# One-hot of buckets kept in PSUM, and five transfers and orders outside the edge passes moved

## What was changed

Five pieces lie outside the edge passes. The transfers that zero the sums, degrees and lists move from ACT's queue in preparation to SyncE's queue in node pass one. The buffers of q split become permanent, and the wait for their stores moves from the end of node pass one to the start of edge pass one, on SyncE alone. In node pass two the hidden layer is computed in two halves of 320 columns where it was 128 and 512; PE's update of a chunk comes behind the turned row, and the first update ahead of the second chunk's hidden layer. The transfer of the loops row moves from the start of edge pass two into node pass two, after chunk 4's step. In edge pass one the one-hot is written to PSUM in float32, copied from there to SBUF in bfloat16 for PE, and multiplied into the values from PSUM; the count comes ahead of the ranks and shares their bank.

```diff
 prepare, scalar
-            act.wait_ge(s.zeros_ready, 1)
-            act.wait_ge(sm.x_in[NC - 1], 16)
-            act.dma_start(tiles(m.aggT[:, :]), over_tiles(m.zeros[:, 0:H], [P, NT, H])).then_inc(sm.zeroed, 16)
-            act.dma_start(tiles(m.degree[:, :]), over_tiles(m.zeros[0:2, 0:H], [2, NT, H])).then_inc(sm.zeroed, 16)
-            act.dma_start(tiles(m.lists[:, :].bitcast(F32)), over_tiles(m.zeros[0:3 * NB, 0:H], [3 * NB, LC // 2 // H, H])).then_inc(sm.zeroed, 16)
 node_pass_one, sync
+            sp.dma_start(tiles(m.aggT[:, :]), over_tiles(m.zeros[:, 0:H], [P, NT, H])).then_inc(sm.zeroed, 16)
+            sp.dma_start(tiles(m.degree[:, :]), over_tiles(m.zeros[0:2, 0:H], [2, NT, H])).then_inc(sm.zeroed, 16)
+            sp.dma_start(tiles(m.lists[:, :].bitcast(F32)), over_tiles(m.zeros[0:3 * NB, 0:H], [3 * NB, LC // 2 // H, H])).then_inc(sm.zeroed, 16)
             for k in range(NC):
...
-                sp.dma_start(chunk_rows(d.q_split, k), tiles(b.qs[u][:, :], 3 * H)).then_inc(s.qs_out[u], 16)
+                sp.dma_start(chunk_rows(d.q_split, k), tiles(m.qs[u][:, :], 3 * H)).then_inc(sm.q_out[u], 16)
             for u in range(2):
                 sp.wait_ge(s.p_out[u], 16 * NC // 2)
-                sp.wait_ge(s.qs_out[u], 16 * NC // 2)
 edges_one_fast
+def parts_stored(eng, sm):
+
+    for u in range(2):
+        eng.wait_ge(sm.q_out[u], 16 * NC // 2)
...
-    count_ps = ps[0:1, 5, 0:SUB * NB]
+    count_ps = ps[0:1, 4, 256:256 + SUB * NB]
+    iota_nb, hot_ps = ps[:, 5, 0:NB], ps[:, 5, 256:256 + SUB * NB]
...
+        parts_stored(sp, sm)
         turns(sp, G // 2, turn)
...
             hot = b.hot[u]
+            pe.matmul(count_ps, m.ones_col[:, :], hot[:, :], start=True, stop=True).then_inc(s.count_ps, 1)
             pe.matmul(rank_ps, m.later[:, :], hot[:, :], start=True, stop=False)
...
-            pe.matmul(count_ps, m.ones_col[:, :], hot[:, :], start=True, stop=True).then_inc(s.count_ps, 1)
...
         def bucket_hot(g, u):
 
-            wait(dve, s.count_ps, g - 1)
-            dve.tensor_tensor(tiles(b.hot[u][:, :], NB), wide(cols(m.bucket, g * SUB, SUB), [P, SUB, NB]),
-                              over_tiles(m.iota_25[:, :], [P, SUB, NB]), ALU.is_equal).then_inc(s.hot_ready, 1)
-            wait(dve, s.hot_ready, g + 1)
+            wait(dve, s.vals_hot, g)
+            dve.tensor_tensor(tiles(hot_ps, NB), wide(cols(m.bucket, g * SUB, SUB), [P, SUB, NB]),
+                              over_tiles(iota_nb, [P, SUB, NB]), ALU.is_equal).then_inc(s.hot_found, 1)
+            wait(dve, s.hot_found, g + 1)
+            wait(dve, s.rank_ps, g - 1)
+            dve.tensor_copy(b.hot[u][:, :], hot_ps).then_inc(s.hot_ready, 1)
             wait(dve, s.list_ps, 2 * (g - 1))
             dve.tensor_tensor(b.vals[u][:, :].rearrange("p (j k b) -> p j k b", k=3, b=NB),
-                              tiles(b.hot[u][:, :], NB).unsqueeze(2).broadcast_to([P, SUB, 3, NB]),
+                              tiles(hot_ps, NB).unsqueeze(2).broadcast_to([P, SUB, 3, NB]),
                               tiles(cols(m.vals3, g * 3 * SUB, 3 * SUB), 3).unsqueeze(3).broadcast_to([P, SUB, 3, NB]),
                               ALU.mult).then_inc(s.vals_hot, 1)
...
+        dve.tensor_copy(iota_nb, m.iota_n[:, 0:NB]).then_inc(s.placed, 1)
+        dve.wait_ge(s.placed, 1)
         transposed(0, 0, 0, 0, 0)
         bucket_hot(0, 0)
 node_pass_two
-        slices = [(512, CW - 512), (0, 512)]
+        HC = CW // 2
+        slices = [(0, 0), (512, HC)]
...
-            sp.wait_ge(s.loops_out, 16)
+                if k == 4:
+                    sp.wait_ge(s.loops_out, 16)
+                    sp.dma_start(tiles(l.loops[:, :], 1), d.loops_row[0:N].rearrange("(c p) o -> p c o", p=BH), allow_slow_non_contiguous=True).then_inc(s.loops_in, 16)
+            sp.wait_ge(s.loops_in, 16)
...
             for k in range(-2, NC + 3):
 
+                if k == -1:
+                    update(0)
                 if there(k - 3):
                     project(k - 3)
...
                 if there(k - 2):
                     transposes(k - 2)
-                if there(k + 1):
-                    update(k + 1)
                 if there(k - 3):
                     turn_row(k - 3)
+                if 0 < k + 1 < NC:
+                    update(k + 1)
...
 edges_two_fast
-        sp.dma_start(tiles(b.loops[:, :], 1), d.loops_row[0:N].rearrange("(c p) o -> p c o", p=BH), allow_slow_non_contiguous=True).then_inc(s.loops_in, 16)
         buckets(sp, bucket)
...
-        dve.wait_ge(s.loops_in, 16)
         buckets(dve, bucket)
```

More of the change, by code:

```diff
@@ L409, in node_pass_one @@
     with ExitStack() as ctx:
-        s = signals(nc, ctx, "n1", NORM + " normed relued h_kept hT_ps hT_moved pq_ps p_moved high rest mid low p_out*2 qs_out*2")
+        s = signals(nc, ctx, "n1", NORM + " normed relued h_kept hT_ps hT_moved pq_ps p_moved high rest mid low p_out*2")
         nb = norm_buffers(nc, ctx, "n1")
-        b = buffers(nc, ctx, "n1", h=([P, CW], F32, 2), p=([P, CW], F32, 2), rest=([P, CW], F32, 2), qs=([P, 3 * CW], BF16, 2))
+        b = buffers(nc, ctx, "n1", h=([P, CW], F32, 2), p=([P, CW], F32, 2), rest=([P, CW], F32, 2))
         hT_ps = ps[:, 0:2, :].rearrange("p b c -> p (b c)")
@@ L415, in node_pass_one @@
         q_ps = [tiles(pq[:, 0:2 * CW], 2 * H)[:, :, H:] for pq in pq_ps]
-        parts = [[tiles(b.qs[u][:, :], 3 * H)[:, :, n * H:(n + 1) * H] for n in range(3)] for u in range(2)]
+        parts = [[tiles(m.qs[u][:, :], 3 * H)[:, :, n * H:(n + 1) * H] for n in range(3)] for u in range(2)]
         block = ctx.enter_context(nc.Block())
@@ L501, in p_and_high @@
                 wait(act, s.p_moved, k + 1)
-                wait(act, s.qs_out[u], 16 * (k // 2))
+                wait(act, sm.q_out[u], 16 * (k // 2))
                 act.activation(parts[u][0], q_ps[u], ACT.Copy).then_inc(s.high, 1)
@@ L553, in _, with edges_one_fast @@
                     transposes(k + 2)
-def edges_one_fast(nc, d, m, ps, s, b):
+def parts_stored(eng, sm):
+    for u in range(2):
+        eng.wait_ge(sm.q_out[u], 16 * NC // 2)
+def edges_one_fast(nc, d, m, ps, sm, s, b):
     z_ps = [ps[:, 0, :], ps[:, 1, :]]
@@ L740, in pick @@
             wait(dve, s.picked, g)
+            wait(dve, s.hot_ready, g + 1)
             dve.tensor_tensor(b.product[:, :], rank_ps, b.hot[u][:, :], ALU.mult).then_inc(s.multiplied, 1)
@@ L860, with edges_one_general @@
            " acc_zeroed divided below powered out_ready out_done")
-def edges_one_general(nc, d, m, ps, s, b):
+def edges_one_general(nc, d, m, ps, sm, s, b):
     acc = d.acc
@@ L886, in tile @@
             scatter_tile(pool, s, b, t, acc)
+        parts_stored(pool, sm)
         pool.wait_ge(s.acc_zeroed, 16)
@@ L952, in branch, with edges_one @@
         block.vector(both(4))
-def edges_one(nc, d, m, ps):
+def edges_one(nc, d, m, ps, sm):
     with ExitStack() as ctx:
         s = signals(nc, ctx, "e1", "rel_in*2 attr_in*2 window_in*2 idx_ready gathered*2 z_ps agg_ps oneT_ready"
-                    " one_ready z_ready silu_ready deg_added agg_added passed ends_ready hot_ready vals_hot rank_ps count_ps multiplied picked"
+                    " one_ready z_ready silu_ready deg_added agg_added passed ends_ready placed hot_found hot_ready vals_hot rank_ps count_ps multiplied picked"
                     " counted advanced based slot_hot slot_near slot_far list_ps listed")
@@ L965, in edges_one @@
         bg = general_buffers(nc, ctx, "e1g", at_dst=([P, 3 * H], BF16), p_src=([P, H], F32), attr=([P, P], F32), z=([P, P], F32))
-        branch(nc, m, m.fits, edges_one_fast(nc, d, m, ps, s, b), edges_one_general(nc, d, m, ps, sg, bg))
+        branch(nc, m, m.fits, edges_one_fast(nc, d, m, ps, sm, s, b), edges_one_general(nc, d, m, ps, sm, sg, bg))
 def node_pass_two(nc, d, m, ps, l):
@@ L974, in node_pass_two @@
         s = signals(nc, ctx, "n2", "x_in*4 pre_ps mid_ready new_ps y_ready normed gammaed biased x1_ready x1_out*3 relued hT_ps hT_moved wh_ps wh_moved"
-                    " ws_out*3 row_ps row_moved row_out*2 loops_out padded split_ps split firsts first_ps located near ok_ready ok_ps judged factored scaled")
+                    " ws_out*3 row_ps row_moved row_out*2 loops_out loops_in padded split_ps split firsts first_ps located near ok_ready ok_ps judged factored scaled")
         sa = signals(nc, ctx, "n2a", "measured aggregated spread rooted shifted")
@@ L1046, in hidden @@
             def hidden(k):
-                for part, (c, n) in enumerate(slices):
+                for part, (to, c) in enumerate(slices):
                     wait(pe, s.mid_ready, 2 * (k - 1) + part + 1)
-                    at = slice(k * CW + c, k * CW + c + n)
-                    out = pre_ps[:, c:c + n]
+                    at = slice(k * CW + c, k * CW + c + HC)
+                    out = pre_ps[:, to:to + HC]
                     pe.matmul(out, m.u1[:, 0:H], m.hT[:, at], start=True, stop=False)
@@ L1123, in hidden @@
```

(18 more changed lines are left out.)

## What the kernel has to compute

```python
h = relu(layernorm(x))
# layer 1: a message for every edge, summed by target, then an update of the nodes
m = silu(concat(h[src], h[dst], edge_attr) @ W1 + b1) @ W2 + b2
agg = segment_sum(m, dst)
h_new = silu(concat(h, agg) @ U1 + ub1) @ U2 + ub2
x = x + layernorm(h + h_new) * gamma + beta
# layer 2: attention; row, col = src, dst
h = relu(layernorm(x)); Wh = h @ W
e = exp(-leaky_relu(Wh[src] @ a_src + Wh[dst] @ a_dst))
out = x + elu(segment_sum(e[:, None] * Wh[dst], src) / segment_sum(e, src)[:, None])
```

## The kernel as it stood

| what | us |
|---|---|
| median of 3 runs | 2002.73 (1998.62 to 2004.56) |
| the profiled execution, its own time | 2005.29 |
| its span | 2003.5 |
| busy: PE, PE weight loads, DVE, ACT, GpSimd | 1677.1, 1424.2, 1517.5, 1127.9, 1404.6 |
| preparation, to the first instruction of node pass one | 0 to 34.25 |
| first and last gather of edge pass one | 109.3, 1181.2 |
| first silu of node pass two, its last move of a row | 1198.34, 1307.69 |
| first gather of edge pass two | 1316.27 |
| store of q split in node pass one, issue to landing (median) | 3.0 |

### One profiled run, no edit

How to read it: one execution, slowest core, us unless ns; L and a number is a source line. 1 busy time by engine, 2 the same in 40 slices (tenths; PEclk the granted TensorE clock), 3 DMA queues, 4 the chain that set the end, 5 groups by cost and what they waited for, 6 DMA issues and landing times. The chain is left out here.

```text
span 2003.5 us, 51296 instructions
## 1 busy us (share of the span) xinstructions
PE 1677.1 (84%) x12732; PEld 1424.2 (71%) x12732; DVE 1517.5 (76%) x4297; ACT 1127.9 (56%) x2495; POOL 1404.6 (70%) x1434
## 2 busy tenths in 40 slices
PE   3968888888888887888788888749999998998997
PEld 2456666666676666666666655549898898988987
DVE  7657777777777777777777757728887887877886
ACT  2533444443444344344444435738898898988986
POOL 1467777777777777777777745747777777777774
PEclk9968889998988899899989888769999999999999
DMA  6454444444444444444444432346666656666663
GB/s 178 138 151 136 127 130 135 135 134 136 134 124 134 130 136 137 134 137 136 120 134 135 134 91 70 94 112 166 166 171 161 177 153 162 172 164 160 174 162 99
DMA packets 223122, 279.55 MB, mean 140 GB/s; under 512 B 66953, under 2 KB 174635, under 8 KB 223075
## 3 DMA queue, kind: packets, MB, share of 16 engines
q1 hardware_dynamic: 171769, 184.92, 32.2%
q0 software_dynamic: 43424, 90.09, 17.6%
q10 hardware_dynamic: 7883, 4.02, 0.8%
HBM read 256.56 MB, written 18.31 MB: 137 GB/s over the span
## 5 line engine op out<-in xcount | busy, mean ns | idle before, releaser
L588 POOL DMA_INDIRECT e_gathered<-p_table,e_idx x832 | 807.0, 970 | 282.7 <-issue 265.7
L1420 POOL DMA_INDIRECT all_hT<-w_table,e_idx x525 | 500.0, 952 | 174.1 <-issue 152.8
L1456 PE MATMUL ps<-all_hT,all_h 128*125 128x129 f32 x3300 | 416.0, 281 | 45.4 <-DVE all_h L1554 44.8
L1456 PEld LDWEIGHTS ps<-all_hT,all_h 128*125 128x125 f32 x3300 | 393.1, 193 | 62.4 <-DVE all_h L1554 57.9
L687 ACT ACTIVATE e_silu<-e_z 128x512 f32<-128x512 f32 x208 | 130.9, 629 | 518.3 <-DVE e_z L713 518.3
L1554 DVE SCALAR_TENSOR_TENSOR all_h<-all_iota,late_at_node,ps 128x250 f32<-128x250 f32 x800 | 324.8, 468 | 103.6 <-ACT ps L1500 101.7
L600 PE MATMUL ps<-e_one,e_silu 128*128 128x42 f32 x1664 | 231.5, 291 | 173.2 <-ACT e_silu L687 129.0
L646 PEld LDWEIGHTS ps<-all_w,e_attr 128*128 128x128 f32 x1664 | 312.3, 221 | 63.9 <-DMA e_attr<-in_attrT 15.1
L600 PEld LDWEIGHTS ps<-e_one,e_silu 128*128 128x128 f32 x1664 | 208.1, 196 | 209.7 <-ACT e_silu L687 151.6
L646 PE MATMUL ps<-all_w,e_attr 128*128 128x128 f32 x1664 | 336.8, 327 | 15.0 <-DMA e_window<-q_split 15.0
L1489 ACT ACTIVATE all_aggT<-e_s_src,all_hT 128x250 f32<-128x250 f32 x725 | 295.6, 490 | 49.3 <-DMA all_hT<-w_table,e_idx 42.8
(11 more groups left out here) (243 smaller groups left out, 2147.2 us busy)
## 6 DMA issues: line engine op xcount, KB each, us to landing
e_attr<-in_attrT SPq DMA_DIRECT2D x104, 512.0 KB
all_h<-w_table SPq DMA_DIRECT2D x150, 198.0 KB
e_window<-w_table SPq DMA_DIRECT2D x150, 198.0 KB
e_rel<-edge_rows SPq DMA_DIRECT2D x104, 252.0 KB
e_gathered<-p_table,e_idx POOLq DMA_INDIRECT x832
all_hT<-w_table,e_idx POOLq DMA_INDIRECT x525
e_window<-q_split SPq DMA_DIRECT2D x208, 31.5 KB
q_split<-n_qs SPq DMA_DIRECT2D x10, 480.0 KB, 3.0
```

The source lines that it names most:

```text
L588: pool.indirect_dma_start(b.gathered[u][:, j * H:(j + 1) * H], None, d.p_table[:, :], bass.IndirectOffsetOnAxis(ap=b.idx[u][:, j:j + 1], a ...
L1420: pool.indirect_dma_start(b.rows[a][:, t * WT:(t + 1) * WT], None, d.w_table[:, :], bass.IndirectOffsetOnAxis(ap=b.idx[a][:, t:t + 1], axi ...
L1456: ins = pe.matmul(sums_ps[u][:, h, :], b.hot[a % 2][:, t * BN + h * BH:t * BN + (h + 1) * BH], b.rows[a][:, t * WT:t * WT + AW], start=(a ...
```

## Measured

The kernel now needs 1.6% less time.

The changed kernel takes 1971.72 us (median of 4, 1967.32 to 1974.99) against 2003.64 us before (median of 4). The ratio is 0.9844, with a 95% interval of 0.9824 to 0.9864: 31 us less, 27 to 35.

The account below looks back on a forecast made before the run. GpSimd was taken to set the pace in both edge passes, with ACT almost full in node pass two. 15 + 7 + 2.5 + 6 + 8.5 = 39 us, not fully paid back, gave 1967 us, 8 times in 10 between 1953 and 1984.

Parts of the forecast that it names:

- The gathers set the pace of edge pass one: Edge pass one: 832 GpSimd gathers of 970 ns set the pace; some 22 us is lateness, 15 us of it removable.
- DVE's extra copy: Edge pass one: one more copy of about 0.3 us in each of 104 groups, about what DVE has to spare.
- The multiply as the cause: Edge pass one: gathers run long, 1.49 us, beside DVE's multiply of one-hot into values, both inputs in SBUF.
- The waits between stages at the start: Preparation: zeroing issued by SyncE, 7 us less; before edge pass one's first gather: q split's last store, 2.5 us less.
- Node pass two: Node pass two: ACT full but for two PE waits of about 0.6 us per chunk; with an earlier start, 6 us less.
- Edge pass two: Start of edge pass two: loops transfer blocks SyncE's queue and window loads; with it moved, ACT starts 8.5 us sooner.

## Review

### Why the prediction held in size and missed two of its steps

The main cause: of 31 us, about 15 come from the one-hot in PSUM and about 18 from the five moves. The kernel before with the one-hot in PSUM alone took 1988.28 us, with the five moves alone 1986.29, with both 1971.72, against 2003.6 to 2003.7 before. They add up because they lie in different stages that follow one another. The one-hot in PSUM helps because DVE's comparison that makes it then reads only one input from SBUF: GpSimd's gathers that start beside it are no longer held until just before it ends. Between 150 and 1150 us of the profile 84 gathers lost 14.6 us that way before; after, 74 start within it and none is held.

**The gathers set the pace of edge pass one, and some 22 us of them was lateness: right.** The 832 gathers fell from 807.0 to 790.0 us; about 3 us came back as new waits for an index, and the pass, first to last gather, shortened by 14.0 us where 15 were predicted. DVE's extra copy, 0.37 us in each of 104 groups, cost at most those 3 us.

**The multiply as the cause: wrong.** The prediction said that a gather is long beside the multiply of the one-hot into the values, whose inputs both lie in SBUF. It was the operation in front of it, the comparison that makes the one-hot, with its two inputs in SBUF as well. In the kernel before, between 150 and 1150 us, 74 gathers start within the comparison and more than 0.13 us before its end, and all 74 are late (longer than their usual 0.94 us), each by what is left of the comparison less 0.12 us; 10 more start some 0.33 us ahead of it, while DVE is still at the operation before, and lose 0.55 us. Counted the same way, one gather starts within the multiply. This is how it looks in the timeline of the kernel before:

```profile
640.19 0.35 DVE L728 TENSOR_TENSOR e_hot<-all_bucket,all_iota 128x200 bf16<-128x200 bf16 x1
640.32 1.03 POOL L588 DMA_INDIRECT e_gathered<-p_table,e_idx  x1 [0.30 <-issue]
640.70 0.78 DVE L732 TENSOR_TENSOR e_vals<-e_hot,all_vals 128x600 bf16<-128x600 bf16 x1 [0.16 <-DVE e_hot L728]
...
650.41 1.49 POOL L588 DMA_INDIRECT e_gathered<-p_table,e_idx  x1 [0.30 <-issue]
650.74 0.35 DVE L728 TENSOR_TENSOR e_hot<-all_bucket,all_iota 128x200 bf16<-128x200 bf16 x1
651.25 0.78 DVE L732 TENSOR_TENSOR e_vals<-e_hot,all_vals 128x600 bf16<-128x600 bf16 x1 [0.16 <-DVE e_hot L728]
```

**Why the float32 one-hot in SBUF kept part of the gain.** The same instructions with that buffer in SBUF took 1975.16 us, a ratio of 0.9849 that lies within the changed kernel's interval (0.9824 to 0.9864). In the pass itself it is clearly behind: first to last gather takes 1066.1 us, 5.9 less than before, where the changed kernel has 14.0 less. The multiply then has two inputs in SBUF, but the comparison still has only one, and DVE's loop and the gathers keep step, so the starts fell in the comparison (74, none held) and rarely in the multiply (4, all held). It isn't the one-hot's own place that decides, but how many inputs the operation that meets the starts reads from SBUF.

**The waits between stages at the start: right.** Preparation ends 7.3 us earlier (7 predicted), as ACT's 10.83 us of issuing no longer stand before the barrier. From the last store of p to the first gather it takes 7.0 us where it took 9.1 (2.5 predicted). Another 2.0 us in node pass one were not predicted; that stretch scatters from execution to execution (61.3 to 66.5 us in seven of the eight profiles, 76.1 in one), so it isn't put down to the change.

**Node pass two: the wrong limit.** The prediction took ACT for full but for two waits on PE of about 0.6 us in each chunk, and expected 6 us from removing them, the earlier first chunk included. Both waits are gone, and ACT waits 1.34 us for DVE in their place: the period of a chunk was 7.67 us and is 7.66. It is set by a loop through GpSimd, 6.75 us of its operations and 0.9 us in which it waits for DVE. With 1.1 us taken from GpSimd's addition of beta (added to one tile of five) the period fell to 6.89 us, and the stage by 7.3 us (one run). That cut did two things: a small operation of DVE, which had ended only with the addition, fell from 1.10 to 0.15 us, and DVE makes GpSimd's next input behind it; how much of the 0.8 us each gave isn't separated. The 2.7 us that the change did bring come from the filling of the pipeline: its first row is moved at 41.5 us behind the stage's first transfer, where it was 45.5, and part of that is lost again further on (the last row leads by 3.1 us).

**Edge pass two: right, a little too large.** With the loops transfer gone from in front of them, the window loads issue in 2.60 us where it was 9.52, and ACT's first wait behind them is 8.1 us shorter (18.56 to 10.49). The stage gained 6.6 us, not 8.5. The gathers span 7.7 us less, mostly the stall of 7.38 us that GpSimd had behind the late ACT and that is now 1.42; behind the last gather there are 1.1 us more. The kernel with the one-hot in PSUM alone, which keeps the loops transfer in its old place, has the stall of 7.38 us too, and no profile of a kernel with the move has one above 1.42. The size is less sure: the stage takes 678 to 684 us in the six profiles with the move, 687 and 684 in the two without.

### What to carry to other kernels

Beside a stream of gathers from GpSimd, count for each DVE operation how many of its inputs lie in SBUF, and look in the trace which operation the gathers' starts fall into; here the comparison's second input and the one-hot in PSUM took 15 us off, and with that input back in SBUF the gathers were as slow as before. When a late instruction seems to wait for an operation's end, test the rule on its start as well, against the operation in front: a chain of fixed durations can make both fit. And an engine's wait is only worth its length when nothing else has the same period; compare the period of every engine's rows before counting it.

### What the runs showed of the hardware

- An operation of DVE that isn't at work yet can hold a gather: 10 gathers of the kernel before that started some 0.33 us ahead of the comparison's recorded start waited until 0.12 us before its end all the same, 1.49 us each.
- It works the other way too. DVE's operation on 5 columns with two inputs in SBUF, 0.15 us alone, took 1.10 us in node pass two after the change: it ended at 1223.73, with GpSimd's addition of beta (1223.71). With that addition cut to one tile it is back at 0.15 us.
- A comparison of 512 bfloat16 in SBUF with a column, so with one large input, holds gathers as well, but not from its first moment: with the float32 one-hot in SBUF, 81 gathers started within it (between 150 and 1150 us, more than 0.13 us before its end). The 47 that started 0.08 to 0.15 us behind its recorded start were held, the 34 in its first 0.08 us were not. In the changed kernel 32 started within it, all in its first 0.04 us, and none was late.
